# Where the pair swap of the rotary embedding is done: a TensorE permutation, or DMAs between partitions

### Which function is being tuned?

```python
def rotate_half(x):
    x1 = x[..., 0::2]
    x2 = x[..., 1::2]
    return jnp.stack((-x2, x1), axis=-1).reshape(x.shape)

def rope(t, cos, sin):
    return t * cos[None, None] + rotate_half(t) * sin[None, None]
...
q_a = rope(q_a, cos_m, sin_m)
q_t = rope(q_t, cos_m, sin_m)
```

### What does the change do?

The permutation matrix and its eight matmuls per chunk are gone. As soon as two blocks of `qr` are written, SyncE issues two DMAs that copy the odd partitions of `qr` to the even ones of `qs` and the reverse; each moves 64 partitions of 4 KB. GpSimd then multiplies `qs` by the sine table in place, VectorE multiplies `qr` by the cosine table in place (once the copies that read it have landed), and adds the two.

```diff
@@ sync
+                if t == T_Q:
+                    for s in range(2):
+                        b = slice(2 * s, 2 * s + 2)
+                        sp.wait_ge(*q_rows.at(j, 2 * s + 2))
+                        sp.dma_start(qs[0:P:2, b, :], qr[1:P:2, b, :]).then_inc(qs_in[s].sem, 16)
+                        sp.dma_start(qs[1:P:2, b, :], qr[0:P:2, b, :]).then_inc(qs_in[s].sem, 16)
@@ gpsimd
                     if t == T_ROT:
-                        pool.wait_ge(*rope_in.at(j, 16))
                         for s in range(2):
                             b = slice(2 * s, 2 * s + 2)
-                            pool.wait_ge(*q_rows.at(j, 2 * s + 2))
-                            pool.tensor_tensor(qs[:, b, :], qr[:, b, :], rope_part(0), ALU.mult
-                                               ).then_inc(cos_done.sem, 1)
+                            pool.wait_ge(*qs_in[s].at(j, 32))
+                            pool.tensor_tensor(qs[:, b, :], qs[:, b, :], rope_part(1), ALU.mult
+                                               ).then_inc(sin_done.sem, 1)
@@ tensor
-                if t == T_ROT:
-                    for b in range(HB):
-                        pe.wait_ge(*q_rows.at(j, b + 1))
-                        last = pe.matmul(ps[:, 4 + b, :], swap[:, :], qr[:, b, :], start=True, stop=True)
-                        if b % 2:
-                            last.then_inc(swap_ps.sem, 1)
@@ vector
                         if s == 0:
                             dve.wait_ge(*rope_in.at(j, 16))
-                        dve.wait_ge(*swap_ps.at(j, s + 1))
-                        dve.wait_ge(*cos_done.at(j, s + 1))
-                        dve.tensor_tensor(qr[:, b, :], ps[:, 4 + 2 * s:6 + 2 * s, :], rope_part(1), ALU.mult
-                                          ).then_inc(sin_done.sem, 1)
+                        dve.wait_ge(*qs_in[s].at(j, 32))
+                        dve.tensor_tensor(qr[:, b, :], qr[:, b, :], rope_part(0), ALU.mult).then_inc(cos_done.sem, 1)
                     for s in range(2):
                         b = slice(2 * s, 2 * s + 2)
+                        dve.wait_ge(*cos_done.at(j, s + 1))
                         dve.wait_ge(*sin_done.at(j, s + 1))
                         dve.tensor_tensor(qr[:, b, :], qr[:, b, :], qs[:, b, :], ALU.add).then_inc(q_done.sem, 1)
```

More of the change, by code:

```diff
@@ L140, in block_kernel @@
         ident = sb("ident", [P, P])
-        swap = sb("swap", [P, P])
         ones = sb("ones", [1, P])
@@ L297, in block_kernel @@
         q_rows = signal("q_rows", HB)
-        swap_set, swap_ps = one("swap_set"), signal("swap_ps", 2)
+        qs_in = [signal(f"qs_in{s}", 32) for s in range(2)]
         cos_done = signal("cos_done", 2)
@@ L737, in mixer @@
                 if kind == "scan" and n == SCAN_TICKS - 1 and is_first(j):
-                    pe.wait_ge(swap_set.sem, 2)
                     pe.wait_ge(w_att.sem, 5 * 16)
@@ L966, in mixer @@
                 if kind == "setup" and n == 1:
[L967 to L971, removed]
                     dve.wait_ge(w_setup.sem, 7 * 16)
```

### What does the profiler show before the change?

The page is one execution under the profiler, slowest core; times in us unless marked ns, Lnnn a source line. Parts: engine busy times, 40 slices in busy tenths (PEclk is TensorE's granted clock), DMA queues, the critical chain, the costliest instruction groups (busy, mean ns, idle before and its releaser), DMA issues.

```text
span 1217.3 us, 13833 instructions
## 1 busy us (share of the span) xinstructions
PE 944.2 (78%) x3992; PEld 706.4 (58%) x3992; DVE 908.3 (75%) x1325; ACT 490.4 (40%) x911; POOL 524.2 (43%) x311
## 2 busy tenths in 40 slices
PE   4845549767589899777779899868689898677996
PEld 2434436355477785266468686356467685454885
DVE  2699996599999967598799977599999965232333
ACT  3534433544246433554236433545245431221442
POOL 1266640353457740443357751353447751001552
PEclk9855558878769899787559899878669898675999
DMA  5111101112023211101013221101023112000431
GB/s 194 36 35 35 52 1 35 36 35 61 18 70 122 73 50 54 36 35 61 18 55 119 78 61 54 36 35 61 18 70 122 61 61 78 1 0 9 121 107 41
DMA packets 36974, 68.42 MB, mean 56 GB/s; under 512 B 3615, under 2 KB 12456, under 8 KB 36894
## 3 DMA queue, kind: packets, MB, share of 16 engines
q1 hardware_dynamic: 36894, 67.46, 16.9%
HBM read 65.14 MB, written 2.30 MB: 55 GB/s over the span
## 4 chain that ended last, share of the span: by engine, by line
PE 40%; issue 23%; DVE 22%; POOL 9%; ACT 3%; DVEq 1%; POOLq 0%; ACTq 0%
PE ps L865 9%; DVE hs L1059 6%; PE ps L942 6%; POOL dbu L526 6%; PE ps L714 5%; PE ps L794 5%; DVE yacc L1111 4%; PE ps L839 4%; PE ps L788 2%; DVE work L1228 2%; POOL work L559 2%; PE ps L773 2%; PE ps L892 1%; DVE xn L1022 1%; PE ps L884 1%
## 5 line engine op out<-in xcount | busy, mean ns | idle before, releaser
L526 POOL TENSOR_TENSOR dbu<-v,bbc 128x1024 f32<-128x1024 f32 x128 | 306.7, 2400 | 252.2 <-DVE hs L1059 131.7
L1059 DVE TENSOR_TENSOR_SCAN hs<-ps,carry,dbu 128x512 f32<-128x512 f32 x256 | 313.4, 1267 | 8.4 <-ACT ps L623 4.5
L623 ACT ACTIVATE ps<-delta,neg_a 128x512 f32<-128x512 f32 x256 | 175.7, 693 | 295.4 <-DVE hs L1059 295.2
L714 PE MATMUL ps<-ident,hs 128*128 128x128 f32 x1024 | 190.5, 345 | 112.2 <-DVE yacc L1111 96.9
L714 PEld LDWEIGHTS ps<-ident,hs 128*128 128x128 f32 x1024 | 158.3, 181 | 146.1 <-DVE hs L1059 72.4
L1111 DVE SCALAR_TENSOR_TENSOR yacc<-ps,ctok,yacc 128x512 f32<-128x512 f32 x240 | 167.3, 738 | 1.2 <-PE ps L714 1.0
L551 POOL TENSOR_TENSOR w_lo<-w13s,w_hi 128x512 fp32r<-128x512 f32 x72 | 94.6, 1315 | 146.6 <-ACT w_hi L689 146.6
L942 PE MATMUL ps<-w2s,work 128*128 128x256 f32 x576 | 141.0, 389 | 0.3
L942 PEld LDWEIGHTS ps<-w2s,work 128*128 128x128 f32 x576 | 109.2, 196 | 16.0 <-DVE work L1234 1.5
L1228 DVE SCALAR_TENSOR_TENSOR work<-work 128x512 f32<-128x512 f32 x72 | 81.6, 1133 | 48.8 <-POOL work L559 48.0
L865 PE MATMUL ps<-x_hi,w_hi 128*128 128x512 f32 x288 | 108.9, 461 | 8.2 <-DVE work L1234 8.1
(11 more groups left out here) (162 smaller groups left out, 1244.2 us busy)
## 6 DMA issues: line engine op xcount, KB each, us to landing
w13s<-in_w SPq DMA_DIRECT2D x72, 256.0 KB, 2.9
bbc<-brow_dram SPq DMA_DIRECT2D x32, 512.0 KB, 3.8
w2s<-in_w SPq DMA_DIRECT2D x36, 256.0 KB, 2.6
cbc<-comb_dram SPq DMA_DIRECT2D x32, 256.0 KB, 3.6
xn<-in_x SPq DMA_DIRECT2D x5, 512.0 KB, 5.5
xt<-in_x SPq DMA_DIRECT2D x4, 512.0 KB, 3.6
rope<-in_rope_q SPq DMA_DIRECT2D x4, 512.0 KB, 4.2
out<-xa SPq DMA_DIRECT2D x4, 512.0 KB, 3.3
```

Of the source, the lines that this page charges most:

```text
L526: pool.tensor_tensor(dbu[:, i % DRING, :, :], v[:, 2 * h:2 * h + 2, :], bbc[:, n // 2 % 2, n % 2, :].rearrange("p (o t) -> p o t", o=1) .t ...
L623: act.activation(ps[:, unit % 2, :], delta[:, q, :], ACT.Exp, scale=neg_a[:, q * NS + m:q * NS + m + 1]).then_inc(da_done.sem, 1)
L714: last = pe.transpose(ps[:, bank, t * P:(t + 1) * P], src(t), ident[:, :])
L1059: dve.tensor_tensor_scan(hs[:, m % 2, q, 0:TC], ps[:, unit % 2, :], dbu[:, n % DRING, q % 2, :], carry[:, m, q:q + 1], ALU.mult, ALU.add). ...
```

### How long did it take before?

| | before |
|---|---|
| median of 3 runs (range), us | 1230.4 (1219.24 to 1231.63) |
| profiled execution: time, us | 1219.24 |
| profiled execution: span, us | 1217.3 |
| granted TensorE clock, mean, share of full | 0.804 |
| PE (TensorE matmul) busy, us (share) | 944.2 (78%) |
| DVE (VectorE) busy, us (share) | 908.3 (75%) |
| ACT (ScalarE) busy, us (share) | 490.4 (40%) |
| POOL (GpSimd) busy, us (share) | 524.2 (43%) |
| chain that ended last: PE / issue / DVE / POOL | 40% / 23% / 22% / 9% |

### Did it help?

The edit cost 1.1% of the run time.

| | before | after |
|---|---|---|
| median, us (20 runs each) | 1229.64 | 1231.74 |
| ratio, 95% interval | | 1.0111, 1.0069 to 1.0153 |
| profiled execution: time / span, us | 1219.24 / 1217.3 | 1226.89 / 1224.7 |
| granted TensorE clock in it | 0.804 | 0.798 |
| PE / DVE / POOL busy, us | 944.2 / 908.3 / 524.2 | 929.7 / 922.6 / 528.2 |

The change made the kernel slower: by 2.1 us (0.2%) between the medians, 4.2 us (0.3%) between the means (1227.7 and 1231.9 us), and 1.1% by the ratio. The ratio compares only the runs within 1.5% of each kernel's fastest; one run of 1206.87 us leaves 5 of 20 in it before, 15 of 20 after, so it is the largest of the three.

The account below looks back on a forecast made before the run. VectorE was taken to bound the middle chunks' rotation, and the chain through the rotation the last chunk. Costs of 6 to 9 and 1 to 2 us made about +8, less TensorE's catch-up +6: 1236 us, range 1222 to 1250.

Parts of the forecast that it names:

- the two costs that were forecast: VectorE queueing in the three middle chunks, 6 to 9 us, and the last chunk's longer chain, 1 to 2 us.
- slower by over 1%: Whole kernel: outcome given a chance of 0.3, beside 0.6 for within 1% and 0.1 for faster by over 1%.
- Taking out the swap matmuls gains nothing at the rotation of a middle chunk: Middle chunks' rotation: the eight removed swap matmuls lie beside other work, while VectorE bounds the place.
- The copies are hidden in the middle chunks: Middle chunks: second half lands at about 511, GpSimd starts its second product at 511.4, ending near 513.7 as before.
- the rival of 6 us copies: Copies take 6 us, not 2.9; GpSimd's second product ends 2 us later per middle chunk, 3 in the last; about 1250 us.
- Queueing costs 2 to 3 us for each middle chunk: Rotation of three middle chunks: two VectorE products of 1.2 us, now reading only SBUF, queue with GpSimd; 6 to 9 us.
- The last chunk costs 1 to 2 us: Last chunk: copies land near 1039.4, GpSimd takes 2.35 us, last add 1.2; sum ready at 1043 to 1044, not 1041.9.
- The removed matmuls let TensorE catch up by some us: Place not named: removed matmuls let TensorE catch up, lowering the sum from about +8 us to +6.

### Why was the prediction right, and where its terms were off?

The prediction was 1236 us (1222 to 1250), 6 us slower and most likely within 1%. The measured median of 1231.74 us lies inside. By the medians (0.2% slower) the likeliest outcome came; by the ratio of 1.011 it was just the next one, "slower by over 1%", which had a chance of 0.3. The range hit proves little, as the kernel before alone ran from 1206.87 to 1241.81 us. What held is the mechanism: the two costs that were forecast, 6 to 9 us and 1 to 2 us (7 to 11 us, taken as 8), came to 4.9 and 2.3 us in the traces. That these add up to 7.2 us and the spans differ by 7.4 us is partly luck, as the clock moved single stretches by several us either way.

The main cause of the slowdown: VectorE's product of the rotation moved from a PSUM operand to SBUF operands, so it queues with GpSimd, which reads only SBUF too. The product stands between VectorE's first scans of each of the three middle chunks. There the pause between the first two pairs of scans grew from 8.8 to 10.5 us on average, and in the second of these chunks the two products went from 1.2 us each to 6.02 us for both. Changing that one operand in the kernel before, with no copy and all swap matmuls (this kernel leaves the pair swap out of its result), gave pauses of 10.5 us, a ratio of 1.0098 (1.0018 to 1.0177) and a mean time 5.6 us longer at equal clock (the granted TensorE clock of each run taken out by the line on which 25 runs of the kernel before lie, 9.05 us for each 0.01). Reading the queries from PSUM again in the changed kernel, all copies kept, gave pauses of 8.3 us and a ratio of 1.0007 (0.9944 to 1.0070). The Trainium skill, SBUF — State Buffer, section "Who interferes with whom", says that a VectorE instruction with two SBUF inputs contends with a GpSimd instruction that reads SBUF, and that one with at most one SBUF input, outside the 2-port perf modes, does not. The traces agree: beside GpSimd the product took 1.20 us from PSUM and 3.0 us on average from SBUF.

Point by point:

- Taking out the swap matmuls gains nothing at the rotation of a middle chunk, as they lie beside other work. Right: TensorE's 14.4 us less work shortened no pause there; its wait for the rotated queries grew from 10.8 to 15.9 us in the second middle chunk.
- The copies are hidden in the middle chunks. Right, and shown for the pauses: the kernel before with the copies added had pauses of 8.8 us on average, unchanged. A 256 KB copy of 64 partitions landed in 2.3 us, less than the 2.9 us assumed, so the rival of 6 us copies did not come. (The 2.9 us were taken from "the only other 256 KB transfer"; there were others, with medians of 2.6 and 3.6 us.) In the second middle chunk the last copy had landed at 516.1 us, before VectorE's first product at 517.7. The Trainium skill, same page and section, has DMA never contending with a compute engine; GpSimd's two products there, the first of which began while the last copy was under way, agree with 4.65 us against 4.66 us with no copy.
- Queueing costs 2 to 3 us for each middle chunk. Right mechanism, a bit too large: 1.8, 1.6 and 1.5 us. Two products of 1.2 us each were queued; but the kernel before lost about 1 us of that to an idle VectorE that waited for GpSimd's product (1.06 us in the second middle chunk). A second trace of the changed kernel had 2.4, 2.2 and 1.9 us.
- The last chunk costs 1 to 2 us. This is the term that was too small: from the start of the last query activation to the first score matmul it went from 7.0 to 9.3 us, 2.3 us more. The wait for the copies was sized well (landed 3.0 us after the last query, forecast 3.7), but GpSimd's product was taken at 2.35 us and the last add at 1.2 us, as if alone. GpSimd's product starts in the same moment as VectorE's second one, and they and the adds queue as in a middle chunk: 3.38 us for GpSimd's product, 4.49 us for the two adds. With the cosine product from PSUM the stretch was 8.3 us instead of 9.3, so about 1 us of the 2.3 is the operand and 1.3 us the path through the copies. With the operand alone in the kernel before it was 0.7 us. With the copies alone it was only 0.2 us, so most of the path's 1.3 us is not the wait itself but GpSimd's product, which has to follow the copies.
- The removed matmuls let TensorE catch up by some us (2 of the 8 us were taken off for it). Suggested, not shown: at equal clock the changed kernel was 3.8 us slower in a repeat on one chip, where the pauses and the last chunk of its traces say 7.2 to 8.9 us; with the queries read from PSUM again it was 3.6 us faster, where they say 0.4; and with the one operand changed and the matmuls kept it was 5.6 us slower, where they say 5.5. That would make the term 3 to 5 us. But the copies alone were 3.7 us slower in four runs where the pauses say nothing, no trace shows the place of the gain, and no run takes out the matmuls alone.

What stays open is the clock. The changed kernel's runs had a lower mean granted clock than the kernel before (0.7906 against 0.7970, 5.8 us at 9.05 us for each 0.01); that is about twice the standard error of the difference. Neither the removed matmuls with short pauses (0.7998 with the PSUM operand) nor the long pauses with the matmuls kept (0.8016 with the operand changed in the kernel before) came with a lower clock. Whether the two together lower it, or the runs fell so, these runs do not settle.

### What carries over to other kernels?

Work taken off TensorE shortens nothing at a place that another engine bounds; look first at what the replacement asks of that engine. Here the replacement asked for 7 to 9 us in the traces, more than TensorE may have given back elsewhere. A two-input VectorE operation beside a busy GpSimd should keep one input in PSUM where it is there anyway: here the query sum was still in PSUM, and reading it with the bias folded in cost 2.7 us for what took 6.0 us from SBUF. When two engines are released by the same event, cost both as queued, not as alone.

### What did the runs show of the hardware?

- The copies between partitions of one SBUF tile, over every second partition with 4 KB each, landed 2.3 us after issue (256 KB), where 256 KB of weights took 2.9 us; each took SyncE 0.47 to 0.60 us to issue.
- GpSimd pays too: its 128x1024 product took 2.35 us alone and 3.38 us when VectorE's product from SBUF was released with it.
- Most of the spread of one kernel's runs goes with the mean granted clock: in 25 runs of the kernel before, 0.781 to 0.818 went with 1238.6 to 1205.1 us, 9.05 us for each 0.01. The 33 us of this spread are several times the effect of the change; about the line the runs scatter by 2.3 us (standard deviation), so kernels are better compared at equal clock.
